# Attention values computed once per quad of batches, and placed by transfers

## The chip, the cores and the metric

One NeuronCore of a Trainium2 chip. TensorE (PE) multiplies, VectorE (DVE), ScalarE (ACT) and GpSimd (POOL) work on elements, SyncE (SP) issues transfers. The metric is the device time of one execution in microseconds (us).

## The reference

64 batches of 128 rows with 128 columns. Each batch is normalised and attends, in 16 heads of 8 columns, to a context of 77 rows with 64 columns; the result is projected, scaled and added. Then each row goes to its two best of eight experts. Cut to the attention:

```python
qh = (q @ Wq + bq).reshape(B, LQ, HEADS, D_K).transpose(0, 2, 1, 3)
kh = (k @ Wk + bk).reshape(B, LKV, HEADS, D_K).transpose(0, 2, 1, 3)
vh = (v @ Wv + bv).reshape(B, LKV, HEADS, D_K).transpose(0, 2, 1, 3)
attn = softmax(einsum('bhqd,bhkd->bhqk', qh, kh) / sqrt(D_K))
out = einsum('bhqk,bhkd->bhqd', attn, vh)
x = x + tanh(g) * (concat(out) @ Wo + bo)
```

## The kernel before, in words

All is float32. Each engine has its own program; they meet by semaphores. A loop of steps k = -4 to 65 (with a tail to 84) does one batch per step, with the work on one batch spread over several steps: scores of batch k-1, weighted sums of batch k-2, projection and second normalisation later, routing of groups of eight batches from step 13 on. Behind it comes the tile stage, in which 71 tiles of 256 rows go through the experts, and then the result. The order within a step is written by hand, the same for all steps, per engine (`step`).

The context is handled in quads of four batches, one quad ahead, in four phases, one per step (`quad` gives quad, buffer and phase):

- phase 0: TensorE turns the four contexts (line 1254), ScalarE brings `ctxT` out of PSUM (636). At the end of its step VectorE copies the first 64 context rows twice side by side into `ctx_pairs` (1026) and the last 13 rows eight times into `ctx_rest` (1029).
- phase 1: the keys (1260), split in a high and a low part (640, 919). SP then places them by head with sixteen transfers (`mask_keys`, 388), one buffer of two per quad.
- phase 2: four matmuls of `ctx_pairs` with `wv` (1264). They put each value on partitions 0 to 63 and again on 64 to 127, so that ScalarE takes the even heads from the first half (646) and VectorE the odd ones from the second (924), into `v_pairs`.
- phase 3: four matmuls of `ctx_rest` with `wv` (1271) put the last 13 rows' values on 104 partitions, eight copies; VectorE masks them by head into `v_rest` (929).

A float32 matmul shows as two instructions, so four are eight in a trace.

The weighted sums (`weighted`, once for each half x of the heads) multiply `v_rest` (1236) and then, for each of four pairs of heads, a block of `v_pairs` (1239) with the turned softmax weights. The block is TensorE's stationary operand: 128 partitions by 32 columns, the even head's values, the odd one's, and two sets of ones for the sums; in this kernel the 32 columns lie next to each other. `v_pairs` is a view of the buffer `late`, and a trace names it so.

A step's order on TensorE, with lines: the quad's matmuls; in every eighth step the counts of the experts chosen (1199, 1202), which wait for `chosen` (885) of VectorE's step before; scores (1190); turned weights (1223, 1227); first weighted sum; transposes (1290 to 1295), which wait for VectorE's copy of the turned weights (806); maxima subtracted (1213); second weighted sum; projections (1312 to 1318), of which the PSUM bank `misc_ps` is shared with the quad's matmuls, so that TensorE first waits for the phase's readers (`quad_read`); second maxima (1213); sums turned back (1328); turned weights of the next batch (1223, 1227). VectorE's order: maxima (798), copy (806), the quad's work, statistics, second maxima (798), routing, reads of projections (960 to 975), `cc` (988), statistics, copy (806), end of routing, labels (1012). ScalarE's: the quad's work, turned weights (628), `tT` (656), exponentials (620, 622) and others. SP's loop over quads: inputs, the context two quads on, `mask_keys`, expert weights; then it fills empty tiles of `routed` and loads the tiles.

Of the kernel before, what the change touches and what calls it, by code (L numbers as in the profile page):

```python
# [26 lines left out]
def flamingo(nc, x, ctx_in, g_xattn, g_ffn, Wq, bq, Wk, bk, Wv, bv, Wo, bo, Wg, bg, W1, b1, W2, b2, out):  # L27
# [34 lines left out]
    with es:  # L62
# [20 lines left out]
        wk = sb("wk", [DC + 1, D])  # L83
        wv = sb("wv", [DC + 1, D])
# [11 lines left out]
        ctx_pairs = sb("ctx_pairs", [DC + 1, CB, 2 * HI])  # L96
        ctx_rest = sb("ctx_rest", [DC + 1, CB, RR])
# [82 lines left out]
        v_pairs = late[:, 0:2 * CB * HALF * CT].rearrange("p (u b j c) -> p u b j c", u=2, b=CB, j=HALF)  # L180
# [23 lines left out]
        kv_weights_in = sem("kv_weights_in")  # L204
        q_weights_in = sem("q_weights_in")
# [7 lines left out]
        copies_done = sem("copies_done")  # L213
# [3 lines left out]
        v_pairs_ps = sem("v_pairs_ps")  # L217
        v_even_done = sem("v_even_done")
        v_odd_done = sem("v_odd_done")
        v_rest_ps = sem("v_rest_ps")  # L220
        v_rest_done = sem("v_rest_done")
# [84 lines left out]
        KM_IN = 16 * HEADS  # L306

# [59 lines left out]
        def _(sp):  # L367
# [23 lines left out]

            def load_experts(part):

                if part < 2:
                    place = experts[:, :, 0:F] if part == 0 else w1_low.rearrange("p (e f) -> p e f", e=E)
                    sp.dma_start(place, W1.rearrange("e d f -> d e f")).then_inc(w1_in, 16)
                if part == 2:
                    for c in range(FC):
                        sp.dma_start(experts[:, :, O_W2 + c * D:O_W2 + (c + 1) * D],
                                     W2[:, c * 128:(c + 1) * 128, :].rearrange("e p d -> p e d")).then_inc(experts_in, 16)  # L400
                if part == 3:
                    with nc.allow_non_contiguous_dma("one bias per partition"):
# [8 lines left out]
            for c in range(QUADS):  # L411
# [4 lines left out]
                mask_keys(c, c % 2)  # L416
                if c in (2, 3, 5, 7):
                    load_experts((2, 3, 5, 7).index(c))
# [171 lines left out]
        def _(act):  # L590
            act.dma_start(wk[0:DC, :], Wk).then_inc(kv_weights_in, 16)
            act.dma_start(wk[DC:DC + 1, :], bk.rearrange("(a n) -> a n", a=1)).then_inc(kv_weights_in, 16)
            act.dma_start(wv[0:DC, :], Wv).then_inc(kv_weights_in, 16)
            act.dma_start(wv[DC:DC + 1, :], bv.rearrange("(a n) -> a n", a=1)).then_inc(kv_weights_in, 16)
# [19 lines left out]
            def step(k, u, turn):  # L614
# [15 lines left out]
                if has_quad(k):  # L630
                    c, pair, phase = quad(k, u, turn)
                    buf = 1 - u // CB
                    if phase == 0:
                        act.wait_ge(ctxT_ps, c + 1)
                        at(act, copies_done, 2 * c)
# [5 lines left out]
                    if phase == 2:  # L641
                        act.wait_ge(v_pairs_ps, c + 1)
                        if isinstance(c, int) and c == 0:
# [3 lines left out]
                            v_pairs[0:HI, buf].rearrange("p b j c -> p (b j) c")[:, :, 0:DK],  # L647
                            misc_ps[0:HI, :].rearrange("p (j c) -> p j c", c=2 * DK)[:, :, 0:DK],
                            ACT.Copy).then_inc(v_even_done, 1)
                if has(k, 2):  # L650
                    turned(k - 2, 1)
# [24 lines left out]
                if has(k, 20):  # L676
# [5 lines left out]
                                         scale=scale_now[:, j:j + 1]).then_inc(row_x, 1)  # L682
                if isinstance(k, int) and k == -1:
# [42 lines left out]
        def _(dve):  # L726
# [8 lines left out]
            pairs = v_pairs.rearrange("p u b j c -> p (u b j) c")  # L735
            nc.vector.memset(pairs[0:HI, :, PAIR:PAIR + DK], 1.0).then_inc(masks_made, 1)
            nc.vector.memset(pairs[HI:128, :, PAIR + DK:CT], 1.0).then_inc(masks_made, 1)
# [55 lines left out]
            def step(k, u, turn):  # L793
# [120 lines left out]
                if has_quad(k):  # L914
# [6 lines left out]
                    if phase == 2:  # L921
                        dve.wait_ge(v_pairs_ps, c + 1)
                        at(dve, av_done, 8 * c - 8)
                        nc.vector.tensor_copy(
                            v_pairs[HI:128, buf].rearrange("p b j c -> p (b j) c")[:, :, DK:2 * DK],
                            misc_ps[HI:128, :].rearrange("p (j c) -> p j c", c=2 * DK)[:, :, DK:2 * DK]).then_inc(v_odd_done, 1)
                    if phase == 3:
                        dve.wait_ge(v_rest_ps, c + 1)
                        nc.vector.tensor_tensor(
                            v_rest[:, buf].rearrange("p b x (c s d) -> p (b x) c s d", s=2, d=PAIR)[:, :, :, 0],  # L930
                            misc_ps[0:RR, :].rearrange("p (a c d) -> p a c d", c=CH, d=PAIR),
                            restmask[:, :].rearrange("p (c d) -> p c d", d=PAIR).unsqueeze(1).broadcast_to(
                                [RR, 2 * CB, CH, PAIR]), ALU.mult).then_inc(v_rest_done, 1)
# [86 lines left out]
                if has_quad(k):  # L1020
                    c, _, phase = quad(k, u, turn)
                    if phase == 0:
                        dve.wait_ge(ctxT_sb, c + 1)
                        at(dve, v_rest_ps, c)
                        rows = ctxT[:, :].rearrange("p (b k) -> p b k", b=CB)
                        nc.vector.tensor_copy(
                            ctx_pairs[:, :, :].rearrange("p b (i k) -> p b i k", i=2),
                            rows[:, :, 0:HI].unsqueeze(2).broadcast_to([DC + 1, CB, 2, HI])).then_inc(copies_done, 1)
                        nc.vector.tensor_copy(
                            ctx_rest[:, :, :].rearrange("p b (h k) -> p b h k", h=HALF),  # L1030
                            rows[:, :, HI:KV].unsqueeze(2).broadcast_to([DC + 1, CB, HALF, RK])).then_inc(copies_done, 1)
# [116 lines left out]
        def _(pe):  # L1148
# [9 lines left out]
            def quad_read(k, u, turn):  # L1158
# [18 lines left out]
            def step(k, u, turn):  # L1177
# [66 lines left out]
                if has_quad(k):  # L1244
# [16 lines left out]
                    if phase == 2:  # L1261
                        pe.wait_ge(copies_done, 2 * c + 2)
                        for j in range(CB):
                            last = nc.tensor.matmul(  # L1264
                                misc_ps[:, j * D:(j + 1) * D],
                                ctx_pairs[:, j, :], wv[:, :],
                                start=True, stop=True)
                        last.then_inc(v_pairs_ps, 1)
                    if phase == 3:
                        for j in range(CB):  # L1270
                            last = nc.tensor.matmul(
                                misc_ps[0:RR, j * D:(j + 1) * D],
                                ctx_rest[:, j, :], wv[:, :],
                                start=True, stop=True)
                        last.then_inc(v_rest_ps, 1)
# [137 lines left out]
```

## Time and profile before

| | |
|---|---|
| median of three runs | 738.51 us (736.03 to 741.77) |
| the profiled execution | 737.92 us, of which its span 736.2 us |
| PE busy | 650.6 us (88%) |
| DVE busy | 539.8 us (73%) |
| ACT, POOL busy | 430.5 us (58%), 429.2 us (58%) |

The span goes from the first to the last instruction in the trace. Busy times are unions; matmuls overlap in their pipeline, so that a busy PE isn't PE at its peak. PEld is TensorE's load of the stationary operand. SPq is SP issuing a transfer.

### The profile page before, as it was taken

The page shows a single profiled execution, that of the slowest core. Times are in us where ns is not written, and L with a number is a line of the kernel's source. Part 1 is how long each engine was busy: PE and PEld are TensorE (multiplying, and loading weights), DVE is VectorE, ACT ScalarE, POOL GpSimd, SP SyncE. Part 2 cuts the span into 40 slices and gives each one's busy share as a digit, 9 for nine tenths or more (in the row PEclk, how much of TensorE's full clock was granted, in tenths as well). Part 3 has the DMA queues.
Part 4 walks back from the last instruction along what each step waited for, and adds up shares of the span by engine and source line. Part 5 has one row for each costly group of instructions (what it writes and reads, how often), then busy time and mean ns, then how long its engine had stood idle before and what let it go on. Part 6 is the DMA issues. An engine that isn't in the chain of part 4 may idle for free.

```text
span 736.2 us, 21454 instructions
## 1 busy us (share of the span) xinstructions
PE 650.6 (88%) x6206; PEld 560.9 (76%) x6206; DVE 539.8 (73%) x1941; ACT 430.5 (58%) x1072; POOL 429.2 (58%) x564
## 2 busy tenths in 40 slices
PE   3699999999999999999999979999999999999400
PEld 2578777777777777777777759999999999999400
DVE  6367678888887777788888757777666666676298
ACT  1266666677777776776666757665555555555100
POOL 0333333357767776777667777777777755555400
PEclk9999999999999999999999989999999999999855
DMA  3113150531511213111114113245332222222299
GB/s 90 26 43 113 42 158 15 125 69 34 95 40 42 63 41 67 39 34 36 39 33 89 39 48 91 82 115 116 88 90 89 86 79 75 75 79 75 89 329 299
DMA packets 89148, 60.32 MB, mean 82 GB/s; under 512 B 39314, under 2 KB 82708, under 8 KB 89076
## 3 DMA queue, kind: packets, MB, share of 16 engines
q1 hardware_dynamic: 70672, 37.23, 21.1%
q0 software_dynamic: 8640, 17.78, 7.4%
q10 hardware_dynamic: 9764, 4.47, 2.1%
q8 instruction: 31, 0.51, 0.3%
q14 instruction: 41, 0.34, 0.2%
HBM read 30.33 MB, written 24.07 MB: 74 GB/s over the span
## 4 chain that ended last, share of the span: by engine, by line
PE 71%; DVE 11%; issue 7%; DMA 4%; ACT 2%; SPq 1%; DVEq 1%; POOL 1%; POOLq 0%; ACTq 0%
PE pair_ps L1383 15%; PE pair_ps L1223 6%; PE av_ps L1239 5%; PE s_ps L1213 4%; PE s_ps L1190 4%; PE s_ps L1367 4%; PE s_ps L1369 4%; PE s_ps L1368 4%; PE misc_ps L1312 4%; PE av_ps L1236 3%; PE misc_ps L1264 2%; DMA late<-routed 2%; PE pair_ps L1290 2%; PE misc_ps L1348 2%; DVE xs L1142 2%
## 5 line engine op out<-in xcount | busy, mean ns | idle before, releaser
L573 POOL DMA_INDIRECT expert_out<-late,row_now x142 | 140.6, 990 | 69.8 <-DVE late L1116 33.6
L711 ACT ACTIVATE late<-s_ps,late 128x256 f32<-128x256 f32 x284 | 111.4, 476 | 72.0 <-PE s_ps L1369 72.0
L559 POOL DMA_INDIRECT routed<-nrow x128 | 130.1, 1017 | 33.1 <-issue 30.9
L1383 PE MATMUL pair_ps<-late 128*128 128x128 f32 x1136 | 138.4, 275 | 0.1
L528 POOL TENSOR_TENSOR rstd<-mean_var,half_power 128x2 f32<-128x2 f32 (+1 forms) x69 | 49.3, 715 | 147.0 <-DVE mean_var L952 146.6
L1383 PEld LDWEIGHTS pair_ps<-late 128*128 128x128 f32 x1136 | 132.9, 192 | 0.4 <-ACT late L711 0.3
L798 DVE TENSOR_REDUCE mx<-s_ps 128x8 fp32r<-128x616 f32 x128 | 102.1, 798 | 25.2 <-PE s_ps L1190 23.4
L628 ACT ACTIVATE pt<-pair_ps 128x512 f32<-128x512 f32 x128 | 76.5, 597 | 56.3 <-PE pair_ps L1223 47.4
L1367 PE MATMUL s_ps<-km 128*128 128x256 f32 x284 | 86.6, 305 | 0.0
L1223 PE MATMUL pair_ps<-ident,p 128*128 128x128 f32 x512 | 81.3, 282 | 0.7 <-ACT pt L628 0.7
L1369 PE MATMUL s_ps<-km 128*128 128x256 f32 x284 | 80.8, 284 | 0.0
L1368 PE MATMUL s_ps<-km 128*128 128x256 f32 x284 | 80.7, 284 | 0.0
L620 ACT ACTIVATE p<-s_ps 128x512 f32<-128x512 f32 x128 | 76.1, 595 | 2.5 <-PE s_ps L1213 2.3
L1213 PE MATMUL s_ps<-mx,neg_ident 128*128 128x312 f32 x256 | 66.8, 343 | 0.7 <-DVE mx L798 0.7
L1223 PEld LDWEIGHTS pair_ps<-ident,p 128*128 128x128 f32 x512 | 57.5, 142 | 12.8 <-issue 11.9
L656 ACT ACTIVATE tT<-pair_ps 128x384 f32<-128x384 f32 (+2 forms) x69 | 32.3, 468 | 53.6 <-PE pair_ps L1295 47.1
L1116 DVE TENSOR_TENSOR late<-pair_ps,late 128x256 f32<-128x256 f32 x71 | 30.1, 424 | 43.6 <-PE pair_ps L1383 43.4
L960 DVE SCALAR_TENSOR_TENSOR qst<-misc_ps,bq_col,qst 128x128 fp32r<-128x128 f32 x64 | 22.4, 350 | 47.6 <-ACT qst L667 47.1
L1098 DVE CAST km<-arena 128x512 fp32r x71 | 31.0, 437 | 32.8 <-issue 22.0
L1239 PE MATMUL av_ps<-pt,late 128*32 128x128 f32 x1024 | 55.0, 287 | 0.0
L1368 PEld LDWEIGHTS s_ps<-km 128*128 128x128 f32 x284 | 54.9, 193 | 0.0
L1367 PEld LDWEIGHTS s_ps<-km 128*128 128x128 f32 x284 | 54.7, 193 | 0.1
(197 smaller groups left out, 1497.8 us busy)
## 6 DMA issues: line engine op xcount, KB each, us to landing
late<-routed SPq DMA_DIRECT2D x71, 129.0 KB
late<-expert_out SPq DMA_DIRECT2D x16, 512.0 KB, 5.8
km<-kst SPq DMA_DIRECT2D x256, 19.2 KB
xs<-in_x SPq DMA_DIRECT2D x8, 512.0 KB
arena<-in_L_ffn_W SPq DMA_DIRECT2D x2, 2048.0 KB, 8.8
out_x<-xs ACTq DMA_DIRECT2D x16, 256.0 KB, 6.0
expert_out<-late,row_now POOLq DMA_INDIRECT x142
arena<-in_L_ffn_W SPq DMA_DIRECT2D x4, 512.0 KB, 5.9
```

Source lines behind the costliest of these rows:

```text
L559: nc.gpsimd.indirect_dma_start(out=routed, out_offset=bass.IndirectOffsetOnAxis(ap=nrow[:, d, c, D + 1:D + 2].bitcast(I32), axis=0), in_=n ...
L573: nc.gpsimd.indirect_dma_start(out=expert_out, out_offset=bass.IndirectOffsetOnAxis(ap=row_now[:, u, s_:s_ + 1], axis=0), in_=yb[:, u, s_, ...
L628: nc.scalar.activation(pt[:, x, 0:CH * T], pair_ps[:, 0, :], ACT.Copy).then_inc(ptA_sb, 1)
L711: nc.scalar.activation(hT[:, v, c, :], st_ps[:, v, c // 2, (c % 2) * TILE:(c % 2 + 1) * TILE], ACT.Gelu_apprx_tanh, bias=wbuf[:, v, O_B1 + ...
L798: nc.vector.tensor_reduce(mx[:, x, :], s_ps[:, 2 * x:2 * x + 2, 0:CH * LK].rearrange("q t (r k) -> q t r k", k=LK)[:, :, :, 0:KV], AX.X, A ...
L1213: last = nc.tensor.matmul(s_ps[:, 2 * x + t, 0:CH * LK], neg_ident[:, :], mx[:, x, t * CH:(t + 1) * CH].unsqueeze(2).broadcast_to([T, CH, ...
L1223: last = nc.tensor.transpose(pair_ps[:, 0, c * T:(c + 1) * T], p[:, x, c * T:(c + 1) * T], ident[:, :])
L1239: last = nc.tensor.matmul(av_ps[c * CT:(c + 1) * CT, x * T:(x + 1) * T], v_pairs[:, buf, j, x * CH + c, :], pt[:, x, c * T:(c + 1) * T], s ...
L1367: nc.tensor.matmul(dst, high, xgT[:, v, :], start=True, stop=False)
L1368: nc.tensor.matmul(dst, low, xgT[:, v, :], start=False, stop=False)
L1369: last = nc.tensor.matmul(dst, high, xgT_low[:, v, :], start=False, stop=True)
L1383: last = nc.tensor.matmul(pair_ps[:, u, s_ * D:(s_ + 1) * D], hT[:, u, c, s_ * 128:(s_ + 1) * 128], wbuf[:, u, O_W2 + c * D:O_W2 + (c + 1) ...
```

## The change

The values are computed by four matmuls of `ctxT` with `wv`, once per quad, onto 77 partitions (phase 2); phase 3 and the copies of phase 0 are gone. `wv` has its columns in another order (done once at the start by ScalarE): a pair's two heads are apart by 32, and within a head the four pairs lie next to each other. ScalarE copies the even heads' first 64 rows straight into `v_pairs`, the odd heads' into `v_rows`; VectorE copies the last 13 rows of all heads into `v_rows`, by head. SP places them: one transfer moves the odd heads to partitions 64 to 127 of `v_pairs`, eight move the last rows of each head to their place in `v_rest`, of which the other places stay zero. TensorE waits for all nine (`v_in`) before the first weighted sum of a batch. In `v_pairs` the four pairs' columns now alternate, so the 32 columns of one block lie four elements, 16 bytes, apart.

```diff
+        v_rows = sb("v_rows", [KV, CB, 2, 2, CT])
-        v_pairs = late[:, 0:2 * CB * HALF * CT].rearrange("p (u b j c) -> p u b j c", u=2, b=CB, j=HALF)
+        v_pairs = late[:, 0:2 * CB * HALF * CT].rearrange("p (u b x s d c) -> p u b x s d c", u=2, b=CB, x=2, s=4, d=DK)
...
+        V_IN = 16 * (HALF + 1)
...
+            def place_values(c, u):
+
+                sp.wait_ge(v_odd_done, c + 1)
+                sp.wait_ge(v_rows_done, c + 1)
+                if c == 0:
+                    sp.wait_ge(masks_made, 9)
+                if c >= 2:
+                    sp.wait_ge(av_done, 8 * c - 8)
+                sp.dma_start(v_pairs[HI:128, u, :, :, 1].rearrange("p b x d c -> p (b x) (d c)"),
+                             v_rows[0:HI, :, :, 1].rearrange("p b x c -> p (b x) c")).then_inc(v_in[u], 16)
+                blocks = v_rest[:, u].rearrange("p b x (c s d) -> p (b x) c s d", s=4, d=DK)
+                heads = v_rows[HI:KV].rearrange("p b x s (c d) -> p (b x) s c d", c=CH)
+                for h in range(HALF):
+                    with nc.allow_non_contiguous_dma("the values of one head"):
+                        sp.dma_start(blocks[h * RK:(h + 1) * RK, :, h // 2, h % 2, :], heads[:, :, h % 2, h // 2, :]).then_inc(v_in[u], 16)
...
                 mask_keys(c, c % 2)
+                place_values(c, c % 2)
...
                     if phase == 2:
-                        act.wait_ge(v_pairs_ps, c + 1)
+                        act.wait_ge(v_ps, c + 1)
...
                         nc.scalar.activation(
-                            v_pairs[0:HI, buf].rearrange("p b j c -> p (b j) c")[:, :, 0:DK],
-                            misc_ps[0:HI, :].rearrange("p (j c) -> p j c", c=2 * DK)[:, :, 0:DK],
+                            v_pairs[0:HI, buf, :, :, 0].rearrange("p b x d c -> p (b x) (d c)"),
+                            misc_ps[0:HI, :].rearrange("p (a s c) -> p a s c", s=2, c=CT)[:, :, 0],
                             ACT.Copy).then_inc(v_even_done, 1)
+                        at(act, v_in[u // CB], (turn + 1) * V_IN)
+                        nc.scalar.activation(
+                            v_rows[0:HI, :, :, 1].rearrange("p b x c -> p (b x) c"),
+                            misc_ps[0:HI, :].rearrange("p (a s c) -> p a s c", s=2, c=CT)[:, :, 1],
+                            ACT.Copy).then_inc(v_odd_done, 1)
...
+                if isinstance(k, int) and k == FIRST:
+                    act.wait_ge(kv_weights_in, 64)
+                    for x in range(2):
+                        nc.scalar.activation(
+                            wv[:, :].rearrange("p (a d c) -> p a d c", d=DK, c=CH)[:, 2 * x:2 * x + 2],
+                            wv_in[:, :].rearrange("p (x c s d) -> p x s d c", x=2, s=2, d=DK)[:, x], ACT.Copy).then_inc(wv_done, 1)
...
                     if phase == 2:
-                        dve.wait_ge(v_pairs_ps, c + 1)
-                        at(dve, av_done, 8 * c - 8)
-                        nc.vector.tensor_copy(
-                            v_pairs[HI:128, buf].rearrange("p b j c -> p (b j) c")[:, :, DK:2 * DK],
-                            misc_ps[HI:128, :].rearrange("p (j c) -> p j c", c=2 * DK)[:, :, DK:2 * DK]).then_inc(v_odd_done, 1)
-                    if phase == 3:
-                        dve.wait_ge(v_rest_ps, c + 1)
-                        nc.vector.tensor_tensor(
...
+                        dve.wait_ge(v_ps, c + 1)
+                        if c >= 1:
+                            dve.wait_ge(v_in[(c - 1) % 2], ((c - 1) // 2 + 1) * V_IN)
+                        nc.vector.tensor_copy(v_rows[HI:KV, :, :, :, :].rearrange("p b x s (c d) -> p (b x s) c d", c=CH),
+                                              misc_ps[HI:KV, :].rearrange("p (a d c) -> p a c d", d=DK, c=CH)).then_inc(v_rows_done, 1)
...
-                if has_quad(k):
-                    c, _, phase = quad(k, u, turn)
-                    if phase == 0:
-                        dve.wait_ge(ctxT_sb, c + 1)
-                        at(dve, v_rest_ps, c)
-                        rows = ctxT[:, :].rearrange("p (b k) -> p b k", b=CB)
-                        nc.vector.tensor_copy(
-                            ctx_pairs[:, :, :].rearrange("p b (i k) -> p b i k", i=2),
-                            rows[:, :, 0:HI].unsqueeze(2).broadcast_to([DC + 1, CB, 2, HI])).then_inc(copies_done, 1)
-                        nc.vector.tensor_copy(
-                            ctx_rest[:, :, :].rearrange("p b (h k) -> p b h k", h=HALF),
-                            rows[:, :, HI:KV].unsqueeze(2).broadcast_to([DC + 1, CB, HALF, RK])).then_inc(copies_done, 1)
...
                 if phase == 2:
-                    pe.wait_ge(v_even_done, c + 1)
                     pe.wait_ge(v_odd_done, c + 1)
-                if phase == 3:
-                    pe.wait_ge(v_rest_done, c + 1)
+                    pe.wait_ge(v_rows_done, c + 1)
...
                     if x == 0:
                         at(pe, cc_done, b)
+                        pe.wait_ge(v_in[buf], (turn if u < 2 else turn + 1) * V_IN)
...
-                                                v_pairs[:, buf, j, x * CH + c, :], pt[:, x, c * T:(c + 1) * T],
+                                                v_pairs[:, buf, j, x, :, :, c].rearrange("p s d -> p (s d)"), pt[:, x, c * T:(c + 1) * T],
...
                     if phase == 2:
-                        pe.wait_ge(copies_done, 2 * c + 2)
+                        if isinstance(k, int) and k < 0:
+                            pe.wait_ge(wv_done, 2)
                         for j in range(CB):
-                            last = nc.tensor.matmul(
-                                misc_ps[:, j * D:(j + 1) * D],
-                                ctx_pairs[:, j, :], wv[:, :],
-                                start=True, stop=True)
-                        last.then_inc(v_pairs_ps, 1)
-                    if phase == 3:
-                        for j in range(CB):
-                            last = nc.tensor.matmul(
-                                misc_ps[0:RR, j * D:(j + 1) * D],
-                                ctx_rest[:, j, :], wv[:, :],
-                                start=True, stop=True)
-                        last.then_inc(v_rest_ps, 1)
+                            last = nc.tensor.matmul(misc_ps[0:KV, j * D:(j + 1) * D], ctxT[:, j * KV:(j + 1) * KV],
+                                                    wv[:, :], start=True, stop=True)
+                        last.then_inc(v_ps, 1)
```

## Rows read from the trace of the kernel before

**Rows 1.** Busy us by stage: start:end, length, PE, PEld, DVE, ACT, POOL; clock, DMA.
```profile
130.00:390.00 260.00, 251.75 (x2645) 198.78 (x2643) 212.80 (x829) 183.28 (x454) 173.63 (x242) 1.00 0.24 54
```

**Rows 2.** Waits of TensorE from 60 to 390 us: us in total, times, longest.
```profile
PE pair_ps L1290 <- DVE pt L806: 6.9, 14, 0.9
```

**Rows 3.** Timeline around the copies: start, us, engine, line, operation, [idle before, releaser].
```profile
251.59 0.42 DVE L1026 COPY ctx_pairs<-ctxT 65x512 f32<-65x512 f32 x1
...
252.21 0.79 DVE L798 TENSOR_REDUCE mx<-s_ps 128x8 fp32r<-128x616 f32 x1
...
253.33 0.32 PE L1290 MATMUL pair_ps<-ident,xn 128*128 128x128 f32 x1 [0.35 <-DVE pt L806]
```

**Rows 4.** Timeline of a step with phase 3.
```profile
262.69 0.27 PE L1227 MATMUL pair_ps<-ident,p 128*104 128x128 f32 x1
...
262.94 1.12 PE L1271 MATMUL misc_ps<-wv,ctx_rest 65*104 65x128 f32 x8
...
263.99 0.71 PE L1190 MATMUL s_ps<-km,qst 32*128 32x312 f32 x12
264.01 0.16 DVE L1012 COPY nrow<-labels 128x4 int32<-128x4 int32 x1
...
265.91 0.33 PE L1290 MATMUL pair_ps<-ident,xn 128*128 128x128 f32 x1
```

**Rows 5.** Timeline of a step without work on a quad, TensorE.
```profile
400.45 0.27 PE L1227 MATMUL pair_ps<-ident,p 128*104 128x128 f32 x1
400.88 0.70 PE L1190 MATMUL s_ps<-km,qst 32*128 32x312 f32 x12 [0.16 <-issue]
```

**Rows 6.** Timeline of a step with phase 3 and the counts.
```profile
238.86 0.21 DVE L885 TENSOR_TENSOR chosen<-onehot 128x64 bf16<-128x64 f32 x1
...
239.12 0.10 PEld L1199 LDWEIGHTS s_ps<-chosen,before 128*128 128x128 bf16 x1 [0.29 <-DVE chosen L885]
```

**Rows 7.** Groups by line, 150 to 400 us: count, busy us, mean ns, idle.
```profile
L929 DVE TENSOR_TENSOR v_rest<-misc_ps,restmask 104x512 f32<-104x512 f32 x10 | 6.8, 679 | 0.0
...
L924 DVE COPY late<-misc_ps 64x256 f32<-64x256 f32 x10 | 4.3, 428 | 0.3
...
L646 ACT ACTIVATE late<-misc_ps 64x256 f32<-64x256 f32 x10 | 3.8, 377 | 1.9 <-issue 1.4 <-PE misc_ps L1264 0.5
```

**Rows 8.** Timeline of a step with phase 2.
```profile
259.09 0.60 ACT L628 ACTIVATE pt<-pair_ps 128x512 f32<-128x512 f32 x1 [0.76 <-issue]
...
260.57 0.80 DVE L798 TENSOR_REDUCE mx<-s_ps 128x8 fp32r<-128x616 f32 x1
...
261.68 0.51 PE L1213 MATMUL s_ps<-mx,neg_ident 128*128 128x312 f32 x2
```

**Rows 9.** Timeline of SP's queue: start us, us, line, transfer, how many.
```profile
13.51 11.84 SPq L388 DMA_DIRECT2D km<-kst  x16
...
193.41 1.49 SPq L406 DMA_DIRECT2D arena<-in_L_ffn_b  x1
...
253.61 11.65 SPq L388 DMA_DIRECT2D km<-kst  x16
...
278.02 11.62 SPq L388 DMA_DIRECT2D km<-kst  x16
```

**Rows 10.** Timeline of TensorE, the first product with the values.
```profile
36.96 0.66 PE L1239 MATMUL av_ps<-pt,late 128*32 128x128 f32 x8
```

**Rows 11.** Groups from 150 to 400 us: loads of the weighted sums.
```profile
L1236 PEld LDWEIGHTS av_ps<-pt,v_rest 104*128 104x128 f32 x160 | 25.0, 191 | 0.0
...
L1239 PEld LDWEIGHTS av_ps<-pt,late 128*32 128x32 f32 x640 | 12.6, 108 | 9.6
```

**Rows 12.** Timeline of one weighted sum.
```profile
266.88 0.16 PEld L1239 LDWEIGHTS av_ps<-pt,late 128*32 128x32 f32 x8
266.88 0.42 PE L1239 MATMUL av_ps<-pt,late 128*32 128x128 f32 x8
```

**Rows 13.** Group of a read with 16 bytes between elements, 150 to 400 us.
```profile
L862 DVE SCALAR_TENSOR_TENSOR shift_now<-mean_var,rstd 128x8 f32<-128x8 f32 x5 | 0.8, 156 | 0.0
```

More of the change, by code:

```diff
@@ L83, in flamingo @@
         wk = sb("wk", [DC + 1, D])
+        wv_in = sb("wv_in", [DC + 1, D])
         wv = sb("wv", [DC + 1, D])
@@ L95, in flamingo @@
         ctxT = sb("ctxT", [DC + 1, CB * KV])
-        ctx_pairs = sb("ctx_pairs", [DC + 1, CB, 2 * HI])
-        ctx_rest = sb("ctx_rest", [DC + 1, CB, RR])
+        v_rows = sb("v_rows", [KV, CB, 2, 2, CT])
         kst = sb("kst", [128, 2, 2, CB * KV], F32R)
@@ L204, in flamingo @@
         kv_weights_in = sem("kv_weights_in")
+        wv_done = sem("wv_done")
         q_weights_in = sem("q_weights_in")
@@ L212, in flamingo @@
         ctxT_sb = sem("ctxT_sb")
-        copies_done = sem("copies_done")
         k_ps = sem("k_ps")
@@ L216, in flamingo @@
         k_done = sem("k_done")
-        v_pairs_ps = sem("v_pairs_ps")
+        v_ps = sem("v_ps")
         v_even_done = sem("v_even_done")
         v_odd_done = sem("v_odd_done")
-        v_rest_ps = sem("v_rest_ps")
-        v_rest_done = sem("v_rest_done")
+        v_rows_done = sem("v_rows_done")
+        v_in = [sem(f"v_in{u}") for u in range(2)]
         km_in = [sem(f"km_in{u}") for u in range(2)]
@@ L592, in _ @@
             act.dma_start(wk[DC:DC + 1, :], bk.rearrange("(a n) -> a n", a=1)).then_inc(kv_weights_in, 16)
-            act.dma_start(wv[0:DC, :], Wv).then_inc(kv_weights_in, 16)
-            act.dma_start(wv[DC:DC + 1, :], bv.rearrange("(a n) -> a n", a=1)).then_inc(kv_weights_in, 16)
+            act.dma_start(wv_in[0:DC, :], Wv).then_inc(kv_weights_in, 16)
+            act.dma_start(wv_in[DC:DC + 1, :], bv.rearrange("(a n) -> a n", a=1)).then_inc(kv_weights_in, 16)
             act.dma_start(wq[:, :], Wq).then_inc(q_weights_in, 16)
@@ L634, in step @@
                         act.wait_ge(ctxT_ps, c + 1)
-                        at(act, copies_done, 2 * c)
+                        at(act, v_ps, c)
                         nc.scalar.activation(ctxT[:, :], misc_ps[0:DC + 1, 0:CB * KV], ACT.Copy).then_inc(ctxT_sb, 1)
@@ L734, in _ @@
             dve.wait_ge(masks_made, 6)
-            pairs = v_pairs.rearrange("p u b j c -> p (u b j) c")
-            nc.vector.memset(pairs[0:HI, :, PAIR:PAIR + DK], 1.0).then_inc(masks_made, 1)
-            nc.vector.memset(pairs[HI:128, :, PAIR + DK:CT], 1.0).then_inc(masks_made, 1)
+            pairs = v_pairs.rearrange("p u b x s d c -> p (u b x) s (d c)")
+            nc.vector.memset(pairs[0:HI, :, 2], 1.0).then_inc(masks_made, 1)
+            nc.vector.memset(pairs[HI:128, :, 3], 1.0).then_inc(masks_made, 1)
             dve.wait_ge(const_made, 5)
@@ L921, in step @@
                     if phase == 2:
-                        dve.wait_ge(v_pairs_ps, c + 1)
-                        at(dve, av_done, 8 * c - 8)
-                        nc.vector.tensor_copy(
-                            v_pairs[HI:128, buf].rearrange("p b j c -> p (b j) c")[:, :, DK:2 * DK],
-                            misc_ps[HI:128, :].rearrange("p (j c) -> p j c", c=2 * DK)[:, :, DK:2 * DK]).then_inc(v_odd_done, 1)
-                    if phase == 3:
-                        dve.wait_ge(v_rest_ps, c + 1)
-                        nc.vector.tensor_tensor(
[L930 to L933, printed above, removed]
+                        dve.wait_ge(v_ps, c + 1)
[3 more added lines that the diff above has]
+                                              misc_ps[HI:KV, :].rearrange("p (a d c) -> p a c d", d=DK, c=CH)).then_inc(v_rows_done, 1)
                 if has_norm(k):
```

## The prediction

> **What bounds the kernel now.** I read first the busy time by stage. In the stretch of the batch loop in which routing runs beside attention, TensorE is busy 251.75 of 260 us, VectorE 212.80, ScalarE 183.28 [rows 1]: TensorE sets the pace, and VectorE is close enough behind it to hold it up. Second, the waits of that stretch: TensorE's largest is for VectorE's copy of line 806, ahead of the transposes of line 1290, 6.9 us in 14 waits [rows 2]. Third, the timeline step by step, which shows where a removed piece shortens a step and where another engine is next. The tile stage behind the loop isn't touched; what the loop saves, the whole saves. A quad of four batches takes four steps, whose extra work I call phases 0 to 3: turn the context, keys, values, values of the last rows.
>
> **The copies of phase 0 (removed).** Lines 1026 and 1029 stand at the end of VectorE's step. In the next step the row maxima begin only behind them: the copies from 251.59, line 798 from 252.21, and TensorE reaches line 1290 at 253.33 after a wait of 0.35 us for VectorE [rows 3]. So they hold VectorE 0.62 us. They precede one step in each quad; from batch 16 on there are 11 of these, and 11 x 0.62 = 6.8 us, about the 6.9 us of waits; a wait as long as the longest, 0.9, keeps 0.3 of it. I take 6.0 us; ends 3 (another chain is right behind) and 6.9. What is late next there is TensorE itself.
>
> **The value matmuls of phase 3 (removed).** Line 1271 comes between line 1227 and the scores of line 1190. With it, from the start of 1227 to the start of 1190 are 263.99 - 262.69 = 1.30 us [rows 4]; in a step without quad work 400.88 - 400.45 = 0.43 us [rows 5]. So 0.87 us comes free, not the 1.12 us that the line is busy. The 16 instances differ:
> - The first lies in the start-up, where TensorE waits for keys: 0.
> - Steps 3, 7 and 11 have no routing beside them, so TensorE alone sets the pace: 3 x 0.87 = 2.6 us.
> - Six steps (15, 23, 31, 39, 47, 55): VectorE is next. Its last instruction of the step before (line 1012) ends at 264.17 [rows 4]; the maxima could begin then. Where VectorE is the releaser, 1290 starts 253.33 - 252.21 = 1.12 us after the maxima [rows 3], so at 265.29 instead of 265.91 [rows 4]: 0.62 each, 3.7 us together.
> - Six steps (19, 27, 35, 43, 51, 59) hold the expert counts ahead of the scores. These wait for `chosen` (line 885): it ends at 239.07, and the count's load starts at 239.12 after idling 0.29 us for it [rows 6]. Freed time only lengthens that wait: 0.
> The masking of line 929, 679 ns [rows 7], goes too, from a place where the maxima had room: 0.
>
> **The value matmuls of phase 2.** Still four (eight instructions), with a load of 77 columns instead of 128. The ends are no gain and 0.1 us per quad; I take 0.05 x 14 = 0.7 us.
>
> **The evacuation of phase 2.** ScalarE makes a second copy like line 646 (377 ns [rows 7]). It is queued ahead of line 628, which idled 0.76 us before it began [rows 8]: hidden, and if that cover were gone, 0.4 us on each quad. VectorE's copy of 64 x 256 (line 924, 428 ns) gives way to one of 13 x 512 out of PSUM with its reads 16 bytes apart. The nearest row with 512 elements out of PSUM is line 929, 679 ns [rows 7]: 0.25 more. Behind it stand the maxima of line 798, which end at 261.37, and line 1213 uses them at 261.68 [rows 8]: room 0.31, so 0. Ends: nothing, and, if each element took twice as long, some 0.55 us more, of which 0.5 per quad is late: 14 x 0.5 = 7 us.
>
> **The nine transfers.** SP issues them behind the sixteen of the keys. Sixteen take 11.65 us, 0.73 each, and the next sixteen begin 24.4 us after these did [rows 9]. Other issues took up to 1.49 (line 406 [rows 9]); no row shows a transfer of 13 partitions in runs of 32 bytes. At 0.73, nine make 6.6 us: keys and values 18.2 us per quad, under the 23 us that a quad would take. Behind them on SP's queue wait the next context load, the inputs, the expert weights and the next quad's keys; a quad's keys are read first in the step in which the next quad's are made, some 22 us after their own issue began, so a slip of up to some 8 us is covered. In the start-up the first keys are issued by 25.35 [rows 9], the nine would be by 31.9, and the first product with `late` runs at 36.96 [rows 10]: hidden, if they land within about 4.5 us. Behind the last quad the filling of `routed` starts 6.6 us later on SP, and the first tile is loaded long before TensorE comes to it: 0. TensorE's added wait stands in the weighted sum beside three waits that show no gap: 0, at most 0.05 on 64 steps (3 us). The two rearranging copies of the weights run on ScalarE in the start-up, while the key masks are cleared: 0.
>
> **The weights 16 bytes apart.** This is the unknown. Line 1239 loads eight times 32 columns per sum, 128 sums in the run (64 steps, two halves). A load of 128 columns takes 191 ns, one of 32 takes 108 [rows 11]: (191 - 108) / 96 = 0.86 ns a column. The eight start within about 0.05 us of each other and are done in 0.16 [rows 12]. One end is nothing. The other is a column four times as dear, so that eight loads are like eight of 128 columns; line 1271, with eight of 104, takes 1.12 us [rows 4], a sum now 0.42 [rows 12]: 0.7 more per sum, 90 us. The nearest row of a strided read is VectorE's: line 862 reads one operand 16 bytes apart, eight elements in 156 ns [rows 13], no more than the 0.16 us that line 1012 takes for four [rows 4]. It is another engine, with few elements, but it shows no price, so I take 0. The Trainium skill (Advanced Engine Details and Errata, SBUF Cachelines) speaks against this: a line has 16 bytes, and an access that goes to another line each time pays. Here each column would be on a line of its own. It names no factor, and no trace here shows one; with a factor of two, an estimate, the time by it would be one of the first two rivals' below, 732.5 or 754 us, and by the row it is mine.
>
> **Sum.** 6.0 + 2.6 + 3.7 + 0.7 = 13.0 us. The profiled execution took 737.92 us (span 736.2 and 1.7 around it); less 13.0 it is 724.9. The median of the three runs, 738.51, is 0.6 higher, so I predict **725.5 us**.
>
> **The rivals.**
> - *Strided loads cost, one after another* (ends on the other side). If a column costs twice 0.86 ns and the eight loads share one path, a sum is 8 x 32 x 0.86 = 0.22 us longer; 128 x 0.22 = 28 us; 725.5 + 28 = 754 us. It decides from 0.10 us per sum on (13.0 / 128). For it: the first products of a sum begin with their loads [rows 12], so no load is made ahead. Against: the eight loads overlap now.
> - *Strided loads cost, side by side.* Four groups of 32 columns load together, and only two rounds are longer: 2 x 32 x 0.86 = 0.055 us; 128 of them 7 us: 732.5 us.
> - *VectorE takes the place.* The strided PSUM copy costs double (7 us, 732.5), or the wait at line 1290 is held by the next VectorE chain and only half of the 6.0 and 3.7 comes (730.5). For it: VectorE is 82% busy in the stretch [rows 1]. Against: its idle time before the maxima.
> - *SP's queue becomes the bound.* At 1.49 us an issue, nine make 13.4, with the keys 25.1 us a quad against 23. Two us a quad are late once the slack of some 8 us is used up after four quads: 12 x 2 = 24, 749 us. It starts at 1.2 us an issue.
> - *The change doesn't relieve TensorE at all*, since other engines hold every step: 738 us. Against it: TensorE's 97% in [rows 1].
>
> **How the numbers follow.** My forecast 0.45; strided loads one after another 0.14; side by side 0.13; VectorE 0.15; SP 0.05; no relief 0.08. A measurement of this kernel tells about 1% from no change: 731.1 to 745.9 us. Faster is my forecast and the lighter part of the VectorE case (0.05): 0.50. Slower are the two of 754 and 749, a little less for cheaper versions of the first: 0.18. The rest, 0.32, is within 1%. The range goes from 720 (6.9, nine times 0.87, and 0.1 on each quad make 16.3: 722, and two for pieces not seen) to 747 (half the price of the heavier load case and past it); the part above is some 0.15. My forecast's own range is 721 to 730.
>
> **What would show it.** Right: the wait at line 1290 for line 806 nearly gone; 0.43 us instead of 1.30 between lines 1227 and 1190 in phase 3 without counts; in count steps a longer idle ahead of the count; loads of the weighted sum still near 108 ns, with eight in 0.16 us; nine issues of about 0.7 us. Wrong: the eight products of a weighted sum spread over clearly more than 0.42 us, VectorE's 13-partition copy over 0.9 us, or SP still issuing when the next quad's keys are made.

## The result and the profile after

The changed kernel takes 727.33 us (median of four runs, 725.98 to 727.74) against 738.86 (736.03 to 741.77) for the kernel before on the same chip: ratio 0.9847, 95% interval 0.9827 to 0.9867. It is faster by 1.5%, 11.5 us; I had forecast 725.5. The profiled executions, whose traces are compared below, have spans of 736.2 and 725.6 us, 10.6 apart.

First the page's part 1 of the changed kernel: busy time, share of the span and instructions of each engine.

```profile
PE 634.9 (88%) x6078; PEld 551.9 (76%) x6078; DVE 524.3 (72%) x1893; ACT 434.7 (60%) x1090; POOL 431.2 (59%) x564
```

TensorE and VectorE lose 16 us of work each, ScalarE gains 4. The busy time by stage, with the columns of [rows 1]:

```profile
130.00:390.00 260.00, 247.81 (x2626) 197.67 (x2624) 208.05 (x821) 190.94 (x478) 181.75 (x251) 1.00 0.29 60
```

TensorE still sets the pace, but is busy 4 us less of 260 than in [rows 1]: a part of what was taken from it became waiting. The waits of TensorE from 60 to 390 us (us in total, times, longest) say on what:

```profile
PE s_ps L1207 <- DVE top L916: 3.8, 3, 1.3
PE s_ps L1207 <- DVE chosen L914: 3.6, 3, 1.2
PE pair_ps L1291 <- DVE pt L835: 2.1, 6, 0.5
```

Line 1291 is line 1290 of before: 6.9 us in 14 waits [rows 2] have become 2.1 in 6. The counts (1207, before 1199) now wait 7.4 us for VectorE; `chosen` and `top` are neighbouring instructions of one chain.

Steps are compared below from the start of one step's scores to the start of the next one's. One plain step before, 5.59 us, and the same step in the changed kernel, 5.65 us:

```profile
65.55 0.70 PE L1190 MATMUL s_ps<-km,qst 32*128 32x312 f32 x12
71.14 0.71 PE L1190 MATMUL s_ps<-km,qst 32*128 32x312 f32 x12
```

```profile
62.61 0.70 PE L1198 MATMUL s_ps<-km,qst 32*128 32x312 f32 x12 [0.16 <-ACT p L640]
68.26 0.70 PE L1198 MATMUL s_ps<-km,qst 32*128 32x312 f32 x12
```

From the first scores to the last these 63 steps take 390.44 us before and 379.67 after, 10.8 less. The first scores come 0.6 us earlier, and behind the last ones 0.8 is given back; there TensorE's clock is on record at its lower level, 0.50, for 10.2 us (before the change for 6.8).

The groups from 150 to 400 us that answer to [rows 7] and [rows 11] (count, busy us, mean ns, idle):

```profile
L1245 PEld LDWEIGHTS av_ps<-pt,v_rest 104*128 104x128 f32 x164 | 25.6, 191 | 0.1
L1248 PEld LDWEIGHTS av_ps<-pt,late 128*32 128x32 f32 x656 | 17.7, 146 | 9.9
L954 DVE COPY v_rows<-misc_ps 13x512 f32<-13x512 f32 x10 | 6.9, 689 | 0.3
...
L664 ACT ACTIVATE late<-misc_ps 64x256 f32<-64x256 f32 x10 | 3.8, 377 | 0.9 <-issue 0.6
L669 ACT ACTIVATE v_rows<-misc_ps 64x256 f32<-64x256 f32 x10 | 3.7, 366 | 0.0
```

A load of 32 columns takes 146 ns, not 108; the contiguous load of line 1245 is unchanged at 191. VectorE's copy out of PSUM, read 16 bytes apart, takes 689 ns: ten more than the contiguous line 929 of the same 512 elements. One weighted sum, as in [rows 12], from the timeline:

```profile
263.05 0.22 PEld L1248 LDWEIGHTS av_ps<-pt,late 128*32 128x32 f32 x8
...
263.05 0.46 PE L1248 MATMUL av_ps<-pt,late 128*32 128x128 f32 x8
```

Eight loads take 0.22 us, not 0.16, and the eight products 0.46, not 0.42. In the trace every step that the change doesn't otherwise touch is longer: 5.65 us for 5.59, 5.96 for 5.90.

### The profile page after: what moved, and what is told of

It reads as the page before. It is cut to its first block, busy times and chain, and to the rows that moved or that the text cites. A ratio compares the mean times of both kernels' runs of the same rounds, so it can differ in the third digit from the quotient of the medians.

```text
span 725.6 us, 21361 instructions
## 1 busy us (share of the span) xinstructions
PE 634.9 (88%) x6078; PEld 551.9 (76%) x6078; DVE 524.3 (72%) x1893; ACT 434.7 (60%) x1090; POOL 431.2 (59%) x564
## 4 chain that ended last, share of the span: by engine, by line
PE 74%; DVE 11%; issue 6%; DMA 4%; SPq 2%; ACT 1%; DVEq 1%; POOL 0%; POOLq 0%; ACTq 0%
PE pair_ps L1384 15%; PE pair_ps L1231 7%; PE av_ps L1248 6%; PE s_ps L1198 5%; PE s_ps L1221 5%; PE s_ps L1368 4%; PE s_ps L1369 4%; PE s_ps L1370 4%; PE av_ps L1245 4%; PE misc_ps L1313 3%; PE pair_ps L1291 2%; DMA late<-routed 2%; PE misc_ps L1274 2%; DVE xs L1152 2%; PE misc_ps L1349 2%
## 5 line engine op out<-in xcount | busy, mean ns | idle before, releaser
L591 POOL DMA_INDIRECT expert_out<-late,row_now x142 | 142.5, 1004 | 68.3 <-DVE late L1126 31.4
L679 ACT ACTIVATE tT<-pair_ps 128x384 f32<-128x384 f32 (+2 forms) x69 | 32.3, 468 | 53.6 <-PE pair_ps L1296 44.3
L1248 PE MATMUL av_ps<-pt,late 128*32 128x128 f32 x1024 | 58.5, 300 | 0.0
L1369 PEld LDWEIGHTS s_ps<-km 128*128 128x128 f32 x284 | 55.3, 195 | 0.0
L1368 PEld LDWEIGHTS s_ps<-km 128*128 128x128 f32 x284 | 55.0, 194 | 0.1
L1370 PEld LDWEIGHTS s_ps<-km 128*128 128x128 f32 x284 | 55.0, 194 | 0.0
```

Source lines behind the costliest of these rows:

```text
L591: nc.gpsimd.indirect_dma_start(out=expert_out, out_offset=bass.IndirectOffsetOnAxis(ap=row_now[:, u, s_:s_ + 1], axis=0), in_=yb[:, u, s_, ...
L1368: nc.tensor.matmul(dst, high, xgT[:, v, :], start=True, stop=False)
L1369: nc.tensor.matmul(dst, low, xgT[:, v, :], start=False, stop=False)
L1370: last = nc.tensor.matmul(dst, high, xgT_low[:, v, :], start=False, stop=True)
```

## The experiments

Each ran beside the kernel before on the same chip; its ratio is to that. Differences from the changed kernel are taken from its median above, which was measured beside another median of the kernel before (738.86, here 737.98 or 738.78), so that they are sure to about 1 us. The theory ahead of the runs: the change gains the copies (about 6 us) and phase 3 outside the count steps, and pays for the loads; in the count steps it gains nothing, because the counts wait for `chosen`. In the short diffs `...` stands for the same rearrangement elsewhere.

**Columns 4 bytes apart.**

```diff
-        v_rows = sb("v_rows", [KV, CB, 2, 2, CT])
+        v_rows = sb("v_rows", [KV, CB, 2, 4, 2, 8])
...
-    v_pairs[:, buf, j, x, :, :, c].rearrange("p s d -> p (s d)")
+    v_pairs[:, buf, j, x, c // 1, :, :, c % 1].rearrange("p s d -> p (s d)")
```

> The changed kernel, but with the 32 columns of a block next to each other (4 bytes apart) as before the change; the odd heads' transfer then writes runs of 32 bytes. Theory: the 16 bytes between the weights' columns cost TensorE about 0.03 us in each of 128 weighted sums. A load of 32 columns falls from 146 ns to about 108, eight of them from 0.22 us to 0.16, the plain steps between 45 and 130 us from 5.65 us to 5.59, and the time from 727.3 us to about 723.5. Rival: the dearer load comes from something else in the change (other transfers beside it, the longer wait ahead of the sum); then the load stays at 146 ns and the time at 727.

723.34 us (721.34 to 724.01), ratio 0.9806 [0.978, 0.9831]. The group of loads:

```profile
L1246 PEld LDWEIGHTS av_ps<-pt,late 128*32 128x32 f32 x672 | 13.3, 108 | 10.1
```

Back at 108, and plain steps are back at 5.59: the theory holds, and the rival falls, since all transfers and waits are still there. Not all of the 4.0 us is the loads, though: by the two ratios it is 3.0. In the two profiled executions the loop from its third scores on differs by 3.0; another 1.6 lies in the first two steps. There TensorE ran slowly until about 37 us in the changed kernel and until 32 here; the scores of the second batch, from the changed kernel's timeline

```profile
33.59 1.15 PE L1198 MATMUL s_ps<-km,qst 32*128 32x312 f32 x12
```

and from this one's:

```profile
32.99 0.71 PE L1196 MATMUL s_ps<-km,qst 32*128 32x312 f32 x12
```

The work ahead of them is the same: TensorE idled 4.1 us for the first keys up to 26.47, and was busy 4.9 of the 6 us from 26 to 32. The granted clock of these stretches isn't known from the column of the stages: it shows 1.00, but the first clock record of the trace begins only at 37.3 us in the changed kernel and at 32.3 here. The run with doubled transfers (below) has the lower of the two levels, 0.50 (1.2 GHz), on record in a later stretch (start:end, length, PE busy; clock):

```profile
68.00:78.00 10.00, 9.63 (x58) 0.50 0.37 85
```

In this stretch the same twelve matmuls take 1.15 us as well:

```profile
75.63 1.15 PE L1201 MATMUL s_ps<-km,qst 32*128 32x312 f32 x12
```

So the start-up runs at the pace of the lower level, and what differs is the moment of the rise. Over the ten traces the first two steps are the longer, the later the first record begins: 11.9 us with 32.3, 13.5 with 37.3, 15.1 with 40.1 (the kernel before). One execution each doesn't say whether the edit moves it.

**Columns 8 bytes apart.** As above, with the pairs interleaved by two (`c // 2`, `c % 2`).

> The changed kernel, with pairs interleaved by two instead of four: columns 8 bytes apart. If a load is dear only once each column is on a line of its own (16 bytes, as the rule of the lines has it): load 108 ns, step 5.59 us, time about 723.5. Rival: the price grows evenly with the distance, a third of the way from 4 to 16 bytes: load about 121 ns, time about 724.8. A second rival, any distance at all costs the full price: 146 ns and 727.

724.25 us (723.16 to 725.41), ratio 0.981 [0.9784, 0.9836].

```profile
L1248 PEld LDWEIGHTS av_ps<-pt,late 128*32 128x32 f32 x664 | 13.2, 109 | 10.0
```

109 ns and 5.59 us: 8 bytes are free. Here the first two steps are as in the changed kernel, and the loop is 2.6 us shorter. Both rivals of this run fall.

**Columns 32 bytes apart.**

```diff
-        v_rows = sb("v_rows", [KV, CB, 2, 2, CT])
+        v_rows = sb("v_rows", [KV, CB, 2, 2 * CT])
...
-    v_pairs[:, buf, j, x, :, :, c].rearrange("p s d -> p (s d)")
+    v_pairs[:, buf, j, :, :, x, c].rearrange("p s d -> p (s d)")
```

> The changed kernel, with the columns 32 bytes apart (every second place unused; the buffer's part is twice as large, so that its clearing at the start is about 1.8 us longer; the odd heads' transfer writes runs of 128 bytes and misplaces their values). By the rule of the lines 32 bytes cost no more than 16: load 146 ns, time about 727, plus at most 2 for the clearing. Rival, a price that grows with the distance (38 ns for 12 bytes more): load about 197 ns, steps 0.09 us longer still, time about 733.

731.77 us (730.99 to 732.18), ratio 0.9919 [0.9895, 0.9943].

```profile
L1248 PEld LDWEIGHTS av_ps<-pt,late 128*32 128x32 f32 x656 | 18.1, 149 | 9.9
```

149 ns: twice the distance costs 3 ns more, and the later steps are 5.65 and 5.96 us as at 16 bytes. The price is a step between 8 and 16, not a slope. The Trainium skill (Advanced Engine Details and Errata, SBUF Cachelines) has a rule from which this follows: lines of 16 bytes, and two accesses to a line are needed to hide its latency. The four runs agree with it; the size, 38 ns on 32 columns, is theirs. The time is 4.4 above the changed kernel's, not at most 2 as expected: the longer clearing delays the first scores by 3.1, and two of the next three steps are 2.3 longer together, the first clock record of this trace beginning only at 46.2 us.

**The copies of phase 0 alone.** In the kernel before, at the copies (the waits for them likewise):

```diff
-                    if phase == 0:
+                    if phase == 0 and isinstance(k, int) and k < 0:
                         dve.wait_ge(ctxT_sb, c + 1)
```

> The kernel before the change, with the two copies of phase 0 (lines 1026 and 1029) made only for the first quad; the values of later quads are computed from the first quad's rows, by the same matmuls. Theory: the copies delay the row maxima of 11 steps, so that the steps of phase 2 fall from 6.6 to 7.2 us towards 6.26, 6.1 us in all: about 732.5 against 738.5 for the kernel before. Rival: the chain behind the copies (statistics, maxima) holds TensorE as long: 736 or more.

732.09 us (731.12 to 732.56) against 738.78, ratio 0.9899 [0.9863, 0.9935]: 6.7 us. From batch 16 on the steps fall by 6.6 in all, the phase 2 steps to 6.27 (some with routing 6.4 to 6.7). The waits of TensorE from 60 to 390 us:

```profile
PE pair_ps L1291 <- DVE pt L807: 1.6, 5, 0.4
```

(Its line 1291 is line 1290.) From 6.9 us in 14 waits to 1.6 in 5: the wait of [rows 2] was mostly these copies, and little takes its place.

**Phase 3 alone.** In the kernel before, at the matmuls (VectorE's masking and the wait likewise):

```diff
-                    if phase == 3:
+                    if phase == 3 and isinstance(k, int) and k < 4:
                         for j in range(CB):
```

> The kernel before the change, with phase 3 (the matmuls of line 1271, their masking and the wait behind them) done only for the first two quads; the last rows' values of later quads stay those of the second. Theory: the two early steps and six more without counts fall by 0.82 each, the six count steps by nothing: 6.6 us, about 732. By the terms of the prediction (0.87 for the early ones, 0.62 for the six): 5.5 us, 733. Rival, VectorE holds those six steps anyway: 736 to 737. If the count steps fell too, 727.

731.70 us (729.62 to 732.72), ratio 0.9903 [0.9867, 0.9939]: 7.1 us. In the trace each of steps 7, 11 and the six without counts falls by 0.87 to 0.88, and the count steps by nothing. But the steps right behind the six give back 1.8 in all: +0.04, +0.70, +0.10, +0.16, +0.17 and +0.62. There TensorE waits for VectorE at line 1290:

```profile
PE pair_ps L1290 <- DVE pt L806: 8.3, 16, 1.3
...
PE s_ps L1199 <- DVE top L887: 3.8, 3, 1.3
PE s_ps L1199 <- DVE chosen L885: 3.6, 3, 1.2
```

So the eight steps are worth 8 x 0.87 - 1.8 = 5.2 us, by the prediction's terms 5.5; my theory ahead of the runs, with 6.6, had not counted the giving back. The other 1.9 of the 7.1 may be the start: the first two steps are 2.9 us shorter in this profiled execution, though phase 3 is done in them as before; the first clock record begins at 32.9 us here, at 40.1 in the kernel before. The waits of the counts are, to the digit, those of the changed kernel.

**The counts behind the scores.** In the changed kernel:

```diff
-                    if has_group(k, u) and u == 3:
-                        counts(group(u, turn))
                     for n, (qpart, kpart) in enumerate(((0, 0), (1, 0), (0, 1))):
...
                                 last.then_inc(s_done, 1)
+                    if has_group(k, u) and u == 3:
+                        counts(group(u, turn))
```

> The changed kernel, with the counts of experts moved on TensorE from ahead of the scores to behind them. Theory: in the six steps with phase 3 and counts, the 0.87 us that line 1271 gave free were spent waiting for `chosen`; with the counts behind the scores that wait goes. These six steps fall from 6.77 us by about 0.9 each: 5.4 us, time about 722. Rival: VectorE's chain behind `chosen` (sums of the counts, labels) then comes late by as much and holds the transposes or the maxima: the steps stay, time 726 or more.

721.12 us (720.23 to 721.88), ratio 0.9775 [0.9749, 0.9801]: 6.2 below the changed kernel. The scores on either side of a count step, 6.85 us apart in the changed kernel, here 5.42:

```profile
127.00 0.70 PE L1196 MATMUL s_ps<-km,qst 32*128 32x312 f32 x12
132.42 0.70 PE L1196 MATMUL s_ps<-km,qst 32*128 32x312 f32 x12 [0.16 <-ACT p L640]
```

The six count steps fall by 1.35 to 1.43 each, to 5.42 (one to 5.45); the counts now belong to the step that follows, which grows by 0.61 to 0.67. That leaves 4.6 us in the loop; the rest of the 6.2 lies behind it, where the traces vary by some 3 us from kernel to kernel. The rival falls. In this kernel the counts' first matmul starts a sum in a bank that already holds scores, which changes that bank's part of the softmax in these steps: as I read the code, the maxima then replace its scores instead of coming off them. The Trainium skill (Advanced Engine Details and Errata, PSUM Accumulation) has it that a starting matmul clears the marks of what was written, not the data, in the whole bank that it writes to, and that where a mark is clear the next matmul overwrites; no trace shows marks. The last experiment starts the counts without clearing.

**The transfers of the last rows twice.** The run doubles eight of the nine, not all as its expectation says, and the second copies go to a tile of their own:

```diff
+        spare = sb("spare", [RR, CB, 2, 128])
...
                         sp.dma_start(blocks[h * RK:(h + 1) * RK, :, h // 2, h % 2, :], ...).then_inc(v_in[u], 16)
+                        sp.dma_start(spares[h * RK:(h + 1) * RK, :, h // 2, h % 2, :], ...).then_inc(v_in[u], 16)
```

> The changed kernel, with each of the nine transfers of a quad issued twice, the same data to the same place. Theory: SP is no bound now, with 12 us for the keys and 7.6 for the values in some 23.5 us a quad; with 15.2 for the values it is 27 and more, SP falls behind by 3 to 4 us a quad once its lead is used up, and the time grows by some 30 to 50 us, to 760 to 775. If it stays at 727, a quad's issues have far more room than this sum says.

802.23 us (799.99 to 804.97), ratio 1.0849 [1.0805, 1.0894]: 75 us more than the changed kernel. In the changed kernel SP's queue from one quad's keys to the next reads (start, us, line, how many):

```profile
246.08 11.67 SPq L389 DMA_DIRECT2D km<-kst  x16
257.86 0.66 SPq L401 DMA_DIRECT2D late<-v_rows  x1
258.57 6.90 SPq L407 DMA_DIRECT2D v_rest<-v_rows  x8
...
269.61 11.67 SPq L389 DMA_DIRECT2D km<-kst  x16
```

19.4 us of 23.5. With eight more, two quads' keys in this experiment's queue:

```profile
68.36 11.67 SPq L390 DMA_DIRECT2D km<-kst  x16
...
95.89 11.67 SPq L390 DMA_DIRECT2D km<-kst  x16
...
124.83 15.23 SPq L390 DMA_DIRECT2D km<-kst  x16
```

27.5 and 28.9 us, with nothing between but issues; and the chain that ended last, by engine and by line:

```profile
SPq 49%; PE 34%; issue 6%; DVE 6%; DMA 3%; DVEq 1%; ACT 1%; POOL 0%; POOLq 0%; ACTq 0%
```

SP is the bound here, as the theory has it, but the price was set too low. From the second quad's keys to the tenth's go 238.8 us, in the changed kernel 188.2: 6.3 us a quad more, nearly the whole of the eight added issues (8 x 0.86 = 6.9), where I had taken 3 to 4. The 4 us of room shown above are those of a late quad. In the first ten SP also issues inputs and expert weights, and waits little: the changed kernel is close to SP's bound there, though behind the first keys no wait of TensorE for keys shows it in that trace. The waits of SP for the keys to be made, in the changed kernel and here (us in total, times, longest):

```profile
SPq L389 <- DVE kst L948: 35.7, 12, 5.5
```

```profile
SPq L390 <- DVE kst L951: 3.0, 1, 3.0
```

TensorE's mean granted clock is 0.915 here, 0.963 in the changed kernel, so that some of the 75 us may be the clock and not SP's issuing itself.

**Both edits: columns 4 bytes apart, counts behind the scores.**

```diff
                     nc.tensor.matmul(now_ps, before[:, :], chosen[:, :, :].rearrange("p b e -> p (b e)"),
-                                     start=True, stop=False, skip_group_check=True)
+                                     start=not behind, stop=False, skip_group_check=True)
```

with `behind=True` for the counts in the loop (their first matmul then starts no sum of its own, so that the scores' bank isn't cleared a second time), and the diffs of the two runs above.

> [...] Theory: the two gains add up, 4.0 us of the spacing and 4.8 us of the counts (6 pairs of steps of 0.74, and some behind the loop): 718 to 719, 2.7% below the kernel before. Rival: with shorter sums VectorE's labels are late, and half the counts' gain goes: 721.

718.43 us (717.46 to 720.06), ratio 0.9719 [0.9691, 0.9747]: 2.8% below the kernel before, 8.9 us below the changed one. The gains nearly add up: from the third scores to the last the loop is 7.4 us shorter than the changed kernel's, with each edit alone 3.0 and 4.7. TensorE at a count step of this kernel:

```profile
227.47 0.27 PE L1233 MATMUL pair_ps<-ident,p 128*104 128x128 f32 x1
227.90 0.70 PE L1194 MATMUL s_ps<-km,qst 32*128 32x312 f32 x12 [0.16 <-ACT p L640]
228.91 0.21 PE L1205 MATMUL s_ps<-chosen,before 128*128 128x72 bf16 x1 [0.30 <-issue]
```

The scores follow line 1233 after 0.43 us, as in a step without quad work [rows 5], and TensorE idles 0.30 ahead of the counts.

## Why the prediction was right

The direction and most terms came out, each at its place; the total, 1.8 us too low, hides one term that was wrong and gains that were not foreseen, one of them luck.

- **Copies:** 6.0 forecast, 6.6 from batch 16 on with the copies alone gone. That most of the 14 waits were theirs is shown. One more place was overlooked: in the start-up the first quad's copies stand ahead of VectorE's part of the first keys. Before and after the change:

```profile
12.39 0.41 DVE L1026 COPY ctx_pairs<-ctxT 65x512 f32<-65x512 f32 x1
...
12.72 0.37 DVE L1029 COPY ctx_rest<-ctxT 65x416 f32<-65x416 f32 x1
13.01 0.47 DVE L919 TENSOR_TENSOR kst<-misc_ps,kst 128x308 fp32r<-128x308 f32 x1
```

```profile
12.39 0.47 DVE L948 TENSOR_TENSOR kst<-misc_ps,kst 128x308 fp32r<-128x308 f32 x1
```

  SP issues the first keys behind it, from 12.89 instead of 13.51 [rows 9], and the first scores come at 26.47 instead of 27.07: 0.6 us. With the copies left for the first quad alone they come at 27.05.
- **Phase 3 without routing:** 0.87 each for steps 7 and 11; 0.87 and 0.88 with phase 3 alone gone, 0.81 and 0.82 in the changed kernel, whose loads take 0.05 to 0.06 a step. Step 3 can't be told from the start: it loses 1.64, but TensorE's slow stretch ends at another time there (the first clock record begins at 37.3 us, before at 40.1).
- **Six steps with VectorE next:** 0.62 each, 3.7 in all: 0.87 less 0.25 that VectorE would hold back at the transposes. The changed kernel's timeline, as [rows 4]:

```profile
255.18 0.27 PE L1235 MATMUL pair_ps<-ident,p 128*104 128x128 f32 x1
255.61 0.70 PE L1198 MATMUL s_ps<-km,qst 32*128 32x312 f32 x12 [0.16 <-ACT p L640]
...
256.50 0.16 DVE L1034 COPY nrow<-labels 128x4 int32<-128x4 int32 x1
256.58 0.79 DVE L827 TENSOR_REDUCE mx<-s_ps 128x8 fp32r<-128x616 f32 x1
...
257.69 0.33 PE L1291 MATMUL pair_ps<-ident,xn 128*128 128x128 f32 x1
```

  Line 1235 to the scores takes 0.43, as forecast. The maxima directly follow VectorE's last instruction of the step before (line 1034), as the prediction has it, and 1291 comes 1.11 after them (1.12 in the prediction): 2.08 from the scores, not 1.92 as in [rows 4]; 0.16 is given back here, of which the sum's dearer loads are some 0.03. The other five give back from nothing to 0.7 us. The two largest are steps in which VectorE has more work ahead of the maxima; the largest, with line 1041:

```profile
159.09 0.16 DVE L1034 COPY nrow<-labels 128x4 int32<-128x4 int32 x1
159.16 0.69 DVE L1041 TENSOR_TENSOR arena<-arena 128x512 fp32r<-128x512 f32 x1
...
159.77 0.79 DVE L827 TENSOR_REDUCE mx<-s_ps 128x8 fp32r<-128x616 f32 x1
...
160.81 0.33 PE L1291 MATMUL pair_ps<-ident,xn 128*128 128x128 f32 x1 [0.60 <-issue]
```

  In all 6 x 0.87 - 1.8 = 3.4 with phase 3 alone gone. The mean, taken from one step, was nearly right; the spread was not seen.
- **Count steps:** 0 forecast, and 0.06 to 0.08 longer measured, mostly the loads. The freed time went into the wait for `chosen`, from the changed kernel's timeline beside [rows 6]:

```profile
231.66 0.21 DVE L914 TENSOR_TENSOR chosen<-onehot 128x64 bf16<-128x64 f32 x1
...
231.92 0.10 PEld L1207 LDWEIGHTS s_ps<-chosen,before 128*128 128x128 bf16 x1 [1.44 <-DVE chosen L914]
```

  1.44 us of idling instead of 0.29. Moving the counts shows that the order held these steps.
- **Narrower load of phase 2:** 0.05 a quad; the plain phase 2 step takes 6.26 before and 6.21 with columns 8 bytes apart.
- **Evacuation:** 0 forecast, 0 found. The strided read out of PSUM takes 689 ns on 679, and the same copy takes 689 ns too where it reads next to each other (columns 4 bytes apart), so that the distance costs nothing:

```profile
L952 DVE COPY v_rows<-misc_ps 13x512 f32<-13x512 f32 x10 | 6.9, 689 | 0.3
```

  The plain phase 2 step is no longer than before (6.21 against 6.26, columns 8 bytes apart), so ScalarE's second copy is hidden.
- **Transfers:** nine take 7.6 us a quad, 0.84 each and not 0.73; the cover held, and the term stays 0. The first quad's were issued by 32.5 us, 31.9 forecast.
- **The step that failed** is "it shows no price, so I take 0" for the weights 16 bytes apart. The runs show 38 ns a load, (146 - 108) / 32 = 1.2 ns a column on top of 0.86, 0.06 us a step, and some 3 us of the whole (2.6 and 3.0 by the loops of the kernels at 8 and 4 bytes, 3.1 and 4.0 by their medians). The rival "side by side" had the mechanism and a price of 0.055 a sum; 0.03 was paid. VectorE's eight elements of line 862 were no guide to TensorE's loads. What made up for some of it was not foreseen: the first scores 0.6 earlier, 0.6 more from the copies, and some 0.8 of the two steps at the start. The last is luck as far as the traces tell: TensorE's slow stretch ended 2.8 us earlier in the one execution than in the other.

## What to carry to other kernels

Cut an engine's work at the step, not in the sum: of sixteen equal pieces taken from TensorE, six gained nothing because the next instruction in its order waited for another engine, and moving that instruction brought back most of it. When data is laid out for the writer, look at the reader that repeats most: here a float32 stationary operand was read at 8 bytes' distance for free, and not at 16. Count a queue's issues by their number, and by how many more would fill it, before adding to it: this one took nine a quad at no cost, and eight more made the kernel 10% slower.

## What the runs showed of the hardware

- TensorE's load of 32 float32 columns: 108 ns at 4 bytes' distance, 109 at 8, 146 at 16, 149 at 32.
- VectorE's copy of 13 x 512 float32 out of PSUM takes 689 ns whether it reads its elements 4, 8 or 16 bytes apart.
- SP takes 0.66 us to issue the transfer of odd heads and 0.86 for each of the eight smaller ones (6.90 / 8), of 3.2 KB and runs of 32 bytes.
- In the start-up the twelve score matmuls take 1.15 us for 0.71 until some moment in the first three steps. They take 1.15 too in a stretch of the run with doubled transfers whose granted clock is 0.50 by the record, while in the start-up no clock is on record until the slow stretch ends. The moment differs between the traces (the first record begins at 32.3 to 46.2 us), and the first two steps take 11.9 to 15.2 us with it (the run with doubled transfers apart). The Trainium skill (TensorE: Matmul & The Clock Gate, Part 1: The HAM clock gate) has TensorE begin at the lower of its two levels, 1.2 GHz, and rise to 2.4 once it has been kept busy, at a moment that varies from run to run. The durations and their spread agree with that.
